# Grouping the four weight loads of the temporal output projection ahead of the residual load

### Which function is being tuned?

```python
def _temporal_experts(xt, idx, qw, qb, kw, kb, vw, vb, pw, pb):
    q = ...; k = ...; v = ...                       # (B, T, H, HD), T = 1250, H = 8, HD = 64
    logits = jnp.einsum('bthd,bshd->bhts', q, k) * HD ** (-0.5)
    logits = jnp.where(causal, logits, -jnp.inf)
    att = jax.nn.softmax(logits, axis=-1)
    o = jnp.einsum('bhts,bshd->bthd', att, v).reshape(B, T, D)
    o = jnp.einsum('btd,bod->bto', o, pw[idx]) + pb[idx][:, None, :]
    return xt + o
...
xt = _ln(x, norm_t_w, norm_t_b)
temporal_out = _temporal_experts(xt, idx_t, ...)
fused = _cross_mha(spatial_out, temporal_out, cross_in_w, cross_in_b, cross_out_w, cross_out_b)
```

### Which lines change?

Four weight units of the output projection were loaded as two and two, with the reload of `XR` and the load of `bcol` (the bias columns of the cross attention) between them. Now all four are loaded by one call ahead of the three waits and the two loads. Each load keeps its wait on `w_split`; the third (j=2) waits for the first unit's cut and the fourth (j=3) for the second unit's. Nothing else is changed.

```diff
             load_units(UNIT["kt"], 8, e_t * 16 + (T0 + 4))
             eng.wait_ge(pj["qk"].a, 20)
             load_heads(KT_)
-            load_units(UNIT["ut"], 2, e_t * 16 + (T0 + 12))
+            load_units(UNIT["ut"], 4, e_t * 16 + (T0 + 12))
             eng.wait_ge(A.cut, 26 * H)
             eng.wait_ge(sp["t"].st0, 32)
             eng.wait_ge(sp["t"].st1, 32)
             eng.dma_start(XR, xt_d).then_inc(xr_in, 16)
             eng.dma_start(bcol[:], qkv_bias[2 * NEXP, :, :]).then_inc(bcol_in, 16)
-            load_units(UNIT["ut"] + 2, 2, e_t * 16 + (T0 + 14))
             load_row(3, ROWB["vc"])
             eng.wait_ge(qc_st, 16 * 4)
             eng.dma_start(QK[:, 0, :, :], qc_d).then_inc(qc_in, 16)
```

### What did one profiled run look like?

How to read it: one execution, slowest core, us unless ns; L and a number is a source line. 1 busy time by engine, 2 the same in 40 slices (tenths; PEclk the granted TensorE clock), 3 DMA queues, 4 the chain that set the end, 5 groups by cost and what they waited for, 6 DMA issues and landing times.

```text
span 1696.5 us, 26357 instructions
## 1 busy us (share of the span) xinstructions
PE 1586.5 (94%) x9714; PEld 1346.9 (79%) x9714; DVE 1136.7 (67%) x1810; ACT 874.2 (52%) x1735; POOL 745.0 (44%) x608
## 2 busy tenths in 40 slices
PE   2788999699999999999999999999999998899997
PEld 1467977588788888888788998878888887678876
DVE  7998735731788988850288885168888887843423
ACT  3796322421588888731178772158878874300100
POOL 3220222144536455233568873353546476632330
PEclk9999999799999999999999999999999999899999
DMA  3000011253021111051223222302211210110111
GB/s 101 19 26 2 26 50 57 76 193 74 1 61 31 32 32 44 20 201 57 61 61 62 58 84 99 85 1 52 41 31 32 61 63 19 38 37 26 49 37 60
DMA packets 37352, 91.62 MB, mean 54 GB/s; under 512 B 6462, under 2 KB 8980, under 8 KB 36717
## 3 DMA queue, kind: packets, MB, share of 16 engines
q1 hardware_dynamic: 37229, 89.99, 19.1%
HBM read 45.40 MB, written 13.86 MB: 35 GB/s over the span
## 4 chain that ended last, share of the span: by engine, by line
PE 80%; DVE 10%; ACT 5%; issue 3%; POOL 1%; DVEq 1%; DMA 0%; SPq 0%; ACTq 0%; POOLq 0%
PE ps L1092 14%; PE ps L1073 13%; PE ps L765 11%; PE ps L766 11%; PE ps L767 11%; PE ps L1058 8%; PE ps L1059 7%; PE ps L1017 1%; PE ps L1018 1%; PE ps L1108 1%; ACT F L1265 1%; ACT F L1359 1%; ACT R L1278 1%; DVE F L1661 1%; PE ps L952 1%
## 5 line engine op out<-in xcount | busy, mean ns | idle before, releaser
L1278 ACT ACTIVATE R<-ps 125x500 fp32r<-125x500 f32 (+3 forms) x632 | 291.7, 508 | 145.1 <-PE ps L1073 143.7
L1860 DVE TENSOR_REDUCE TB<-ps 125x1 f32<-125x1250 f32 (+4 forms) x240 | 299.6, 1263 | 81.8 <-PE ps L1059 56.3
L597 POOL TENSOR_TENSOR w_hi<-w_raw,zero 128x512 fp32r<-128x512 f32 x92 | 107.2, 1166 | 532.7 <-PE ps L767 284.3
L1869 DVE TENSOR_TENSOR R<-ps,R 125x500 fp32r<-125x500 f32 (+3 forms) x632 | 324.2, 570 | 10.8 <-ACT R L1278 10.8
L1265 ACT ACTIVATE F<-ps,TB 125x1250 f32<-125x1250 f32 (+4 forms) x240 | 276.1, 1157 | 90.0 <-DVE TB L1860 90.0
L1092 PE MATMUL ps<-R 125*128 125x252 f32 (+1 forms) x2080 | 288.9, 286 | 2.3 <-DVE F L1912 2.3
L1073 PE MATMUL ps<-ident,F 125*125 125x125 f32 x2040 | 258.8, 274 | 8.3 <-ACT F L1265 7.2
L1092 PEld LDWEIGHTS ps<-R 125*128 125x128 f32 x2080 | 256.0, 189 | 2.6 <-DVE R L1869 1.6
L1073 PEld LDWEIGHTS ps<-ident,F 125*125 125x125 f32 x2040 | 238.5, 189 | 11.7 <-ACT F L1265 11.3
L1058 PE MATMUL ps<-R 128*125 128x512 f32 (+5 forms) x624 | 239.7, 385 | 5.2 <-DVE R L1869 4.0
L597 POOL TENSOR_TENSOR R<-R,zero 128x1250 fp32r<-128x1250 f32 (+1 forms) x48 | 108.9, 2269 | 261.5 <-DMA R<-F 257.2
(11 more groups left out here) (211 smaller groups left out, 2411.2 us busy)
## 6 DMA issues: line engine op xcount, KB each, us to landing
R<-F SPq DMA_DIRECT2D x96, 312.5 KB, 5.2
w_raw<-in_weights SPq DMA_DIRECT2D x88, 256.0 KB, 2.6
F<-in_weights SPq DMA_DIRECT2D x3, 1024.0 KB, 8.1
x_d<-F SPq DMA_DIRECT2D x10, 250.0 KB
zt_d<-F SPq DMA_DIRECT2D x1, 2500.0 KB, 13.6
F<-zt_d SPq DMA_DIRECT2D x1, 2500.0 KB, 9.1
xt_d<-F SPq DMA_DIRECT2D x4, 625.0 KB, 3.0
qc_d<-F SPq DMA_DIRECT2D x4, 625.0 KB, 6.2
```

Source lines behind the costliest of these rows:

```text
L597: return eng.tensor_tensor(to, a, zero[0:to.shape[0], :].to_broadcast(list(to.shape)), ALU.add)
L1278: eng.activation(probs_run(K, n, 0, part, lo, hi), ps[0:P, 3 * (n % 2) + bank, P * (lo - j0):P * (hi - j0)] .rearrange("p (c t) -> p c t", ...
L1860: ins = eng.tensor_reduce(out=ngm[0:P, 2 * (n % 2) + part:2 * (n % 2) + part + 1], in_=flat(n % 2)[0:P, at:at + P * blocks], op=ALU.max, a ...
L1869: eng.tensor_tensor(probs_run(K, n, 1, part, lo, hi), ps[0:P, 3 * (n % 2) + bank, P * (lo - j0):P * (hi - j0)] .rearrange("p (c t) -> p c ...
```

### How fast was the old version?

| | before |
|---|---|
| median of 3 runs | 1701.1 us (1698.3 to 1703.29) |
| the profiled execution | 1698.3 us, span 1696.5 us |
| TensorE (PE) busy | 1586.5 us, 94% |
| VectorE (DVE) busy | 1136.7 us, 67% |
| ScalarE (ACT) busy | 874.2 us, 52% |
| GpSimd (POOL) busy | 745.0 us, 44% |
| chain that ended last | PE 80%, DVE 10%, ACT 5%, issue 3% |
| DMA | 91.62 MB, mean 54 GB/s |

### What was predicted before the run?

The prediction took TensorE to set the time at the output projection: 5.8 us of wait for the late residual plus 1.2 us of reduced clock, +7.0 us, giving 1708.1 us, between 1704.3 and 1711.5.

### What happened to the run time?

The edit cost 0.54% of the run time.

| | before | changed |
|---|---|---|
| median | 1702.35 us (8 runs, 1698.3 to 1705.71) | 1711.22 us (8 runs, 1705.43 to 1714.24) |
| ratio to before | | 1.0054, 95% interval 1.0034 to 1.0075: +9.2 us (5.8 to 12.8) |
| both kernels timed again, beside each other | 1703.78 us (17 runs) | 1711.02 us (6 runs), ratio 1.0042 (1.0026 to 1.0058): +7.2 us |
| profiled execution, its span | 1698.3 us, 1696.5 us | 1706.54 us, 1704.7 us |
| TensorE (PE) busy | 1586.5 us | 1589.1 us |

The change made the kernel slower. The engines do the same work: 26357 instructions in both profiles, and 91.62 MB moved. The new line of the profile is a wait. The changed kernel is one line shorter behind the edit, so line 1944 after is line 1945 before.

The account below looks back on a forecast made before the run.

Parts of the forecast that it names:

- What bounds the place: At the temporal attention's output projection TensorE sets the time; block 2 may start only after the first eviction, which reads XR.
- What the change moves: On the load queue, the fourth weight load's wait moves the XR load's issue from 995 us to about 1038.1.
- The wait: In front of projection block 2: XR lands after 10.5 us, at 1048.6, so TensorE stands still for 5.8 us.
- The clock: Behind the wait in front of block 2, TensorE resumes at granted clock 0.50, costing 1.2 us.
- The sum of the terms: For the output projection and all behind it: TensorE's wait and the clock loss together add 7.0 us.
- the base of the sum: Whole kernel before the change: 1701.1 us, median of three executions, to which the forecast added 7.0 us.
- everything behind the wait shifts with it: Behind projection block 2: all later work follows TensorE's chain and shifts by the same delay.
- The rival: At the XR load: alone at 402 GB/s, lands in 6.4 us, TensorE waits 1.7 us; 1702.8 us, within 0.3% given 0.15.

### Why was the prediction right in its mechanism and low in its time?

**What bounds the place (right).** The forecast said that TensorE sets the time there, and that it may start block 2 of the temporal output projection only when VectorE has evicted block 0, for which the residual must have been loaded. In the changed kernel TensorE waited 5.02 us in front of block 2 for that eviction, and VectorE, ahead of it, stood idle for 13.1 us until the residual had landed.

**What the change moves (right).** The forecast was that the fourth weight load, waiting for a cut that comes only after the attention, would hold back the residual load behind it on SyncE's queue, from 995 us to about 1038.1. It was issued at 1039.6 in a profile that ran 1.45 us late at this place, 1038.2 without that. This is the main cause of the slowdown: with only the fourth load put back behind the residual load, and the third left ahead, the residual was issued at 1006 us and the kernel took 1.0002 (0.9991 to 1.0012) of the time before. What matters is the wait of the fourth load, not the number of loads ahead.

**The wait (5.8 us forecast, 5.0 measured).** The landing of the residual was taken as 10.5 us and was 9.9. Block 2 began 12.21 us after block 1, which is 5.2 us later than the 7.03 us of the kernel before.

**The clock (1.2 us forecast, 1.4 to 1.6 measured).** Behind the wait TensorE worked some 3.1 us at a granted clock of 0.50, which is 1.2 GHz, and then again at 2.4 GHz. The block behind the wait took 8.39 and 8.54 us in two traces, and 6.94 in the kernel before (1051.58 - 1044.64). With dummy matmuls in the wait the clock stayed at 1.00 and that block took 7.03 us. The Trainium skill, "TensorE: Matmul & The Clock Gate", section "What's actually happening", says that the throttled clock is the default and that activity releases it; the two traces with and without work in the wait agree. The forecast scaled its term from another place, where TensorE began again at 0.50 after 8.2 us of idle time, at 336 us. There the clock had fallen earlier, while TensorE still worked, so that this place doesn't show what a wait does to the clock; the window (its length, PE busy, granted clock, DMA share, GB/s) lies ahead of the idle time, which began at 328 us:

```profile
326.00:328.00 2.00, 1.50 (x9) 0.50 0.00 0
```

**The sum of the terms (7.0 us forecast, 6.6 and 6.8 in two traces).** Measured from the start of block 1 of the projection to the first eviction of the cross key product, the changed kernel took 34.73 and 34.92 us where the kernel before took 28.10.

**The step that failed: the base of the sum, with a range that had no room for it.** The forecast added its 7.0 us to 1701.1 us, the median of three executions of the kernel before, and closed the range at 1711.5, 3.4 us above its centre. That base was too low: the kernel before had a median of 1702.35 in eight executions, and of 1703.5 and 1703.8 in two later sets of 24 and 17. On 1703.5 the same 7.0 us would have given 1710.5. The median of the changed kernel was 1711.22, and its ratio of 1.0054 on 1702.35 makes 1711.5, the end of the range. Of the 3.1 us between forecast and median 1.25 us is the base. The other 1.9 us is a timed cost, 9.2 us (5.8 to 12.8), above the forecast sum, which put everything outside the wait and the clock at nothing. Whether there is more is open: a second timing gave a ratio of 1.0042 (1.0026 to 1.0058), 7.2 us, and both intervals hold the 6.6 to 6.8 us of the traces.

Executions differ by half-clock stretches that come in one and not in another: the profile of the changed kernel had one between 845 and 850 us, 190 us ahead of the change, and began the changed place 1.45 us late. Over 19 executions of the changed kernel the time and the mean granted clock were correlated at -0.75. A range around a small effect has to hold this scatter, that of the base as well.

**What the forecast did not see (a second limit).** It said that everything behind the wait shifts with it. But the late residual load also puts 5000 KB, residual and cross queries, ahead of the first weight unit of the cross keys, for which GpSimd waited until 1060.6 in the changed kernel. There it cost nothing, since TensorE was already late by the first wait. With the residual left out of the eviction, but still loaded late, TensorE passed block 2 on time and waited 3.17 us for the key weights. With the residual in four loads, the first eviction waiting only for the first of them, the first wait was gone too, and 0.23% (0.09 to 0.37) stayed. With the first key weights also ahead of the query reload the kernel took 1.0002 (0.9992 to 1.0013) of the time before, though the residual was as late as in the changed kernel. So the two waits, with the half clock that the first brings, are the whole cost within the some 2 us of the interval, and taking away the first alone leaves the second. The Trainium skill, "DMA: Bandwidth & Descriptors", section "Queues, rings and completion order", says that each DMA engine takes the descriptors of a queue in their order; the query reload landed 17.7 us after its issue behind the residual, and 11.6 us without it, which agrees.

**The rival (fell).** The forecast's way to a small cost was that the residual load, alone in the queue, would go at 402 GB/s and land in 6.4 us. It landed in 9.9 us, though this stretch moved up to 460 GB/s.

**The dummy matmuls, timed.** That kernel took 8.7 us more than before (6.0 to 11.4), and its trace shows 4.8 us at the changed place. The difference is its own edit: the 16 matmuls also ran at 744.9 us, in another projection where TensorE had no wait, and put off all behind them by 3.8 us. Without these, 4.9 us are left (2.2 to 7.6), as in the trace.

**Open.** In the trace the kernel without the residual in its eviction loses 3.4 us; timed it loses 6.1 us (3.9 to 8.5). Its profile was of the fastest of six executions, with a mean granted clock of 0.988, and the others had 0.980 to 0.983. Whether a wait makes half-clock stretches elsewhere likelier, or the profile fell on a good execution, isn't settled.

### What carries over to other kernels?

On an engine that issues loads in program order, a load inherits the waits of all the loads ahead of it: before grouping them, ask for each what it waits for and when that comes, and put the loads whose waits end late behind those that are free to go. When a transfer becomes late, follow everything behind it on the queue as well, for a second wait can hide behind the first and come out only when the first is mended. A large operand that is used block by block can be loaded block by block; here that took away the first wait without moving the load. And an edit in a function acts at each of its calls: count how often the new instructions run before a time is laid to one place.

### What did the runs show of the hardware?

The clock can be halved without a long wait ahead of it. In the kernel that loads the residual in four parts and the first key weights ahead of the query reload, TensorE was busy 7.60 of 10 us, with no wait above 1.5 us, and then worked at half clock for about 7 us; the kernel before, at the same place of its work, kept the full clock. The windows of the two (stretch, length, PE busy, granted clock, DMA share, GB/s), the split one first:

```profile
1026.00:1036.00 10.00, 7.60 (x59) 1.00 0.00 1
1036.00:1042.00 6.00, 6.00 (x24) 0.51 0.00 0
1042.00:1044.00 2.00, 2.00 (x9) 0.75 0.00 0
```

```profile
1020.00:1030.00 10.00, 7.60 (x59) 1.00 0.00 1
1030.00:1036.00 6.00, 5.70 (x35) 1.00 0.00 0
1036.00:1042.00 6.00, 5.68 (x27) 1.00 0.49 120
```

The same number of instructions and the same busy time stand ahead of both, and only one lost the clock. Such stretches can make single executions of one kernel differ by some microseconds.

The time to land isn't the size over the rate that the windows show. In the changed kernel each microsecond from 1041 to 1047 moved 400 to 460 GB/s, so that by 1047 about 2.76 MB had moved since 1040 (the sum of the windows), nearly the residual's 2.56 MB and a weight unit of 0.26 MB; the eviction was released only at 1049.6. Loads issued behind the residual, from 1041.7 on, may have a share in these bytes; the windows don't tell them apart:

```profile
1041.00:1042.00 1.00, 1.00 (x6) 1.00 1.34 432
...
1044.00:1045.00 1.00, 1.00 (x7) 1.00 0.94 400
1045.00:1046.00 1.00, 1.00 (x12) 1.00 1.07 460
```
